# Latent attention heads: VectorE's two-input operations read PSUM, four key tiles' denominators move to TensorE, and the order of passes changes

### Which function is being tuned?

```python
c_q = h_t @ W_DQ + b_DQ
c_kv = h_t @ W_DKV + b_DKV
...
q = jnp.concatenate([q_c, q_r], axis=-1)
k = jnp.concatenate([k_c, k_r], axis=-1)
scale = 1.0 / math.sqrt(D_K + D_HR)
scores = jnp.einsum('bhsd,bhtd->bhst', q, k) * scale
attn = jax.nn.softmax(scores, axis=-1)
o = jnp.einsum('bhst,bhtd->bhsd', attn, v_c)
o = o.transpose(0, 2, 1, 3).reshape(b, s, N_HEADS * D_K)
return o @ W_O + b_O
```

### What does the change do?

- VectorE's operations on two inputs that work beside GpSimd's sums now have one of them in PSUM: the division reads the reciprocals in `misc` (they were copied to `osb[1]` by ScalarE, and that copy is gone), `rest_of_keys` reads the keys in the ring, and the maxima `m` and `mrest` lie in a part of `misc`. The ring's pair of a keys pass comes free after `rest_of_keys` rather than after ScalarE's copy.
- `dsum` is gone. The exponentials of key tiles 12 to 15 go to no sum: TensorE multiplies them with ones into `misc` (four more matmuls in `product`). GpSimd adds tiles 0 to 11; in the last head VectorE adds them and GpSimd nothing.
- Per key tile TensorE's order is now two score pairs, two maximum pairs, product; it was two score pairs, a maximum pair, product, a maximum pair.
- The maxima run 10 units ahead rather than 6, and the turning of the maxima (`TURNED`) and the keys (`MAKE`) come four steps earlier.

```diff
-    AHEAD = 6
+    AHEAD = 10
     SUMS = 9
-    MAKE = (17, 21)
-    TURNED = 29
+    MAKE = (13, 17)
+    TURNED = 25
     LAG = 3
     INVERT = (11, 12, 13, 14)
-    BY_DVE = tuple(range(26, S))
+    DIRECT = 12
+    ADDS = DIRECT - 1
...
-        dsum = st.sb("dsum", [P, 2, 2 * CW])
...
-        osb = [st.sb(f"osb{i}", [P, CW]) for i in range(2)]
-        mx, m, mrest = st.sb("mx", [P, NT, 2]), st.sb("m", [P, NT]), st.sb("mrest", [P, NT])
+        osb = st.sb("osb", [P, CW])
+        mx = st.sb("mx", [P, NT, 2])
+        m, mrest = misc[:, P:P + NT], misc[:, P + NT:P + 2 * NT]
...
+        def sums_done(h):
+            return (added_last, 0) if h == LASTH else (added, ADDS * h)
+
         def taken(eng, p, h):
 
-            x = p % 2
-            shares, done = (by_dve, dve_added) if with_dve(h, p) else (by_pool, pool_added)
-            eng.wait_ge(done[x], sums_before(shares, x, h) + max(1, shares[h][x].index(p)))
+            if p // 2 < DIRECT:
+                done, base = sums_done(h)
+                eng.wait_ge(done[p % 2], base + max(1, p // 2))
...
-        freed.update({place["keys", h, x]: (k_copied, 2 * h + x + 1) for h in range(MLA_H) for x in range(2)})
+        freed.update({place["keys", h, x]: (k_rest, 2 * h + x + 1) for h in range(MLA_H) for x in range(2)})
...
-                for h in range(MLA_H):
+                for h in range(LASTH):
                     if h >= 2:
                         pool.wait_ge(z_done, h - 1)
-                    for n in range(1, NT):
+                    for j in range(1, DIRECT):
                         for x in range(2):
-                            if n < len(by_pool[h][x]):
-                                add(pool, psum[h % 2], by_pool, pool_added, n, x, h)
+                            add_pair(pool, h, j, x)
...
-                        pe.wait_ge(z_copied, h - 1)
+                        pe.wait_ge(o_divided, h - 1)
...
+                    if j == DIRECT:
+                        if h:
+                            pe.wait_ge(o_divided, h)
+                        if h + 1 < MLA_H:
+                            pe.wait_ge(m_copied, h + 2)
+                    at = [slot(2 * j + c // 2, h)[:, (c % 2) * CW:(c % 2 + 1) * CW] for c in range(NC)]
+                    if j >= DIRECT:
+                        for c in range(NC):
+                            pe.matmul(misc[DC * c:DC * (c + 1), :], Vt[:, 0, DC:2 * DC], at[c], start=(j == DIRECT), stop=False,
+                                      tile_position=(0, DC * c))
                     for c in range(NC):
-                        at = (c % 2) * CW
-                        ins = pe.matmul(ops[DC * c:DC * (c + 1), :], Vt[:, j, 0:DC],
-                                        slot(2 * j + c // 2, h)[:, at:at + CW], start=(j == 0), stop=(j == NT - 1),
+                        ins = pe.matmul(ops[DC * c:DC * (c + 1), :], Vt[:, j, 0:DC], at[c], start=(j == 0), stop=(j == NT - 1),
                                         tile_position=(0, DC * c))
                     ins.then_inc(pv_done, 1)
                 def denominators(h):
+                    done, base = sums_done(h)
...
+                        pe.wait_ge(done[x], base + ADDS)
...
+                        ins = pe.matmul(misc[DC * c:DC * (c + 1), :], Vt[:, 0, DC:2 * DC],
+                                        psum[h % 2][:, c // 2, (c % 2) * CW:(c % 2 + 1) * CW],
+                                        start=False, stop=True, tile_position=(0, DC * c))
...
-                            for unit in maxima_at(h, p - 1):
+                            for unit in maxima_at(h, p - 1) + maxima_at(h, p):
                                 max_pair(*unit)
                             if p > 1:
                                 product(h, p // 2 - 1)
                             elif h:
                                 product(h - 1, NT - 1)
-                            for unit in maxima_at(h, p):
-                                max_pair(*unit)
                         if h + 2 < MLA_H and p in MAKE:
                             make_keys(h + 2, MAKE.index(p))
-                        if h and p == sums_at(h):
+                        if h and p == SUMS:
...
                     act.wait_ge(k_ready, 2 * n)
+                    act.activation(rough_k[h % 2][0:TRIPLE, at], pair_of(("keys", h, pair))[0:TRIPLE, :], ACT.Identity).then_inc(k_rounded, 1)
                     act.activation(kh[h % 3][:, at], pair_of(("keys", h, pair))[:], ACT.Identity).then_inc(k_copied, 1)
-                    act.wait_ge(k_copied, n)
-                    act.activation(rough_k[h % 2][0:TRIPLE, at], kh[h % 3][0:TRIPLE, at], ACT.Identity).then_inc(k_rounded, 1)
...
-                        if h and p == sums_at(h):
-                            act.wait_ge(z_done, h)
-                            act.wait_ge(o_divided, h - 1)
-                            act.activation(osb[1][:], misc[:], ACT.Identity).then_inc(z_copied, 1)
...
                 def rest_of_keys(h, pair):
                     dve.wait_ge(k_rounded, 2 * h + pair + 1)
                     low = rough_k[h % 2][DC:KC, half_of(pair)]
-                    dve.tensor_tensor(low, kh[h % 3][DC:KC, half_of(pair)], low, ALU.subtract).then_inc(k_rest, 1)
+                    dve.wait_ge(k_copied, 2 * h + pair + 1)
+                    dve.tensor_tensor(low, pair_of(("keys", h, pair))[DC:KC, :], low, ALU.subtract).then_inc(k_rest, 1)
...
-                    ch.link(dve.tensor_reduce(m[:], mx[:], AX.X, ALU.max))
-                    split3(ch, dve, [mparts[:, a, :] for a in range(3)], m[:], mrest[:])
+                    ch.link(dve.tensor_reduce(m, mx[:], AX.X, ALU.max))
+                    split3(ch, dve, [mparts[:, a, :] for a in range(3)], m, mrest)
...
-                def sum_late(h, p):
-                    n = by_dve[h][p % 2].index(p)
-                    if p == min(by_dve[h][0] + by_dve[h][1]) and h:
-                        dve.wait_ge(z_done, h)
-                    if n:
-                        add(dve, dsum, by_dve, dve_added, n, p % 2, h)
-
-                def invert(h, piece, z):
-                    at = slice(piece * CW // 4, (piece + 1) * CW // 4)
-                    dve.reciprocal(osb[1][:, at], z[:, at]).then_inc(o_inverted, 1)
+                def invert(h, piece):
+                    at = misc[:, piece * CW // 4:(piece + 1) * CW // 4]
+                    dve.reciprocal(at, at).then_inc(o_inverted, 1)
 
                 def divide(h):
                     dve.wait_ge(o_inverted, 4 * (h + 1))
                     dve.wait_ge(o_copied, h + 1)
-                    dve.tensor_tensor(osb[0][:], osb[0][:], osb[1][:], ALU.mult).then_inc(o_divided, 1)
+                    dve.tensor_tensor(osb[:], misc[:], osb[:], ALU.mult).then_inc(o_divided, 1)
 
...
+                dve.wait_ge(tilt_copied, 1)
                 split_max(0)
...
-                        old_h, old_p = (S * h + p - LAG) // S, (S * h + p - LAG) % S
-                        if old_h >= 0 and with_dve(old_h, old_p):
-                            sum_late(old_h, old_p)
-                        if h + 2 < MLA_H and p - LAG in MAKE:
-                            rest_of_keys(h + 2, MAKE.index(p - LAG))
+                        if h == LASTH and LAG <= p < 2 * DIRECT + LAG and (p - LAG) // 2:
+                            add_pair(dve, h, (p - LAG) // 2, (p - LAG) % 2)
+                        if h + 2 < MLA_H and p - 1 in MAKE:
+                            rest_of_keys(h + 2, MAKE.index(p - 1))
                         if h and p in INVERT:
                             if p == INVERT[0]:
-                                dve.wait_ge(z_copied, h)
-                            invert(h - 1, INVERT.index(p), osb[1])
...
-                for p in range(S - LAG, S):
-                    sum_late(LASTH, p)
                 dve.wait_ge(z_done, MLA_H)
                 for piece in range(4):
-                    invert(LASTH, piece, misc)
+                    invert(LASTH, piece)
```

More of the change, by code:

```diff
@@ L2350, in latent_head_loop @@
         (k_ready, k_copied, k_rounded, k_rest, sc_ready, ex_done, pv_done, z_done, mx_ready, mx_taken, m_split,
-         m_turned, m_copied, o_copied, z_copied, o_out, dve_done, dve_cleared) = (st.sem(n) for n in (
+         m_turned, m_copied, o_copied, o_out, dve_done, dve_cleared) = (st.sem(n) for n in (
              "k_ready", "k_copied", "k_rounded", "k_rest", "sc_ready", "ex_done", "pv_done", "z_done",
-             "mx_ready", "mx_taken", "m_split", "m_turned", "m_copied", "o_copied", "z_copied", "o_out", "dve_done", "dve_cleared"))
+             "mx_ready", "mx_taken", "m_split", "m_turned", "m_copied", "o_copied", "o_out", "dve_done", "dve_cleared"))
         tilt_ready, tilt_split_done, tilt_split, tilt_turned, tilt_scaled, tilt_copied = (st.sem(n) for n in (
@@ L2356, in latent_head_loop @@
         o_inverted, o_divided, o_late = st.sem("o_inverted"), st.sem("o_divided"), st.sem("o_late")
-        pool_added = [st.sem(f"pool_added{i}") for i in range(2)]
```

(53 more changed lines are left out.)

### What did one profiled run look like?

How to read it: one execution, slowest core, us unless ns; L and a number is a source line. 1 busy time by engine, 2 the same in 40 slices (tenths; PEclk the granted TensorE clock), 3 DMA queues, 4 the chain that set the end, 5 groups by cost and what they waited for, 6 DMA issues and landing times. The chain is left out here.

```text
span 4428.2 us, 84879 instructions
## 1 busy us (share of the span) xinstructions
PE 3597.8 (81%) x32357; PEld 1601.8 (36%) x32361; DVE 3120.5 (70%) x4379; ACT 2522.2 (57%) x4851; POOL 1220.2 (28%) x1196
## 2 busy tenths in 40 slices
PE   5769997744787877787999998868995789999957
PEld 4523333723121211332222222445664612222237
DVE  6567774467777777657999994534995489999933
ACT  3436665463244444432888887434543448888844
POOL 2610000522465666300000000034893500000016
PEclk7879999876788888786999999878997879999979
DMA  3221110200000000002000000050001120000012
GB/s 121 69 80 39 38 40 19 82 28 9 1 3 4 3 6 3 17 1 69 23 31 27 25 31 4 10 122 22 1 1 59 58 73 28 31 29 23 21 53 73
DMA packets 80790, 152.48 MB, mean 34 GB/s; under 512 B 20852, under 2 KB 47108, under 8 KB 79492
## 3 DMA queue, kind: packets, MB, share of 16 engines
q1 hardware_dynamic: 54768, 105.16, 7.4%
q0 software_dynamic: 12704, 22.97, 1.8%
q10 hardware_dynamic: 12916, 18.93, 1.3%
HBM read 103.76 MB, written 31.20 MB: 30 GB/s over the span
## 5 line engine op out<-in xcount | busy, mean ns | idle before, releaser
L1516 DVE TENSOR_REDUCE 55_heads_mx<-55_heads_mps 128x1 f32<-128x1024 f32 x512 | 602.4, 1219 | 49.3 <-PE 55_heads_mps L1366 46.6
L1516 DVE TENSOR_REDUCE 32_heads_mx<-32_heads_mps 128x1 f32<-128x1024 f32 x512 | 602.4, 1219 | 48.1 <-PE 32_heads_mps L1366 45.4
L1486 ACT ACTIVATE 55_heads_p<-55_heads_sps 128x512 f32<-128x512 f32 x1024 | 553.7, 596 | 86.7 <-PE 55_heads_sps L1392 83.3
L1486 ACT ACTIVATE 32_heads_p<-32_heads_sps 128x512 f32<-128x512 f32 x1024 | 553.7, 596 | 86.2 <-PE 32_heads_sps L1392 82.8
L2620 ACT ACTIVATE 21_latent_heads_p<-21_latent_heads_ring,1_latent_heads_tilt_bias 128x1024 f32<-128x1024 f32 x256 | 273.3, 1111 | 325.0 <-PE 21_latent_heads_ring L2508 317.5
L1516 DVE TENSOR_REDUCE 7_heads_mx<-7_heads_mps 128x1 f32<-128x1024 f32 (+7 forms) x384 | 333.5, 908 | 147.2 <-PE 7_heads_mps L1374 101.4
L2656 DVE TENSOR_REDUCE 21_latent_heads_mx<-21_latent_heads_ring 128x1 f32<-128x1024 f32 x256 | 305.7, 1217 | 177.0 <-PE 21_latent_heads_ring L2485 175.4
L2428 POOL TENSOR_TENSOR 21_latent_heads_psum<-21_latent_heads_psum,21_latent_heads_p 128x1024 f32<-128x1024 f32 x164 | 391.8, 2425 | 59.6 <-ACT 21_latent_heads_p L2620 58.4
L1486 ACT ACTIVATE 7_heads_p<-7_heads_sps 128x512 f32<-128x512 f32 (+3 forms) x640 | 308.1, 533 | 155.5 <-PE 7_heads_sps L1395 116.0
L1392 PE MATMUL 55_heads_sps<-51_head_rows_qs,51_head_rows_ks 123*32 123x512 bf16 x4096 | 314.4, 383 | 8.8 <-ACT 55_heads_p L1486 5.0
L1392 PE MATMUL 32_heads_sps<-30_head_rows_qs,30_head_rows_ks 123*32 123x512 bf16 x4096 | 314.4, 383 | 8.3 <-ACT 32_heads_p L1486 5.0
(11 more groups left out here) (1218 smaller groups left out, 6851.8 us busy)
## 6 DMA issues: line engine op xcount, KB each, us to landing
3_routed_experts<-in_L0f_experts SPq DMA_DIRECT2D x8, 514.0 KB
9_routed_experts<-in_L0f_experts SPq DMA_DIRECT2D x8, 514.0 KB, 7.2
50_routed_experts<-in_L3f_experts SPq DMA_DIRECT2D x8, 514.0 KB
57_routed_experts<-in_L3f_experts SPq DMA_DIRECT2D x8, 514.0 KB
38_hale_masks_qs<-scratch_q_parts SPq DMA_DIRECT2D x11, 288.0 KB
38_hale_masks_ks<-scratch_k_parts SPq DMA_DIRECT2D x33, 96.0 KB
yT<-scratch_results SPq DMA_DIRECT2D x12, 256.0 KB, 6.0
y<-scratch_results ACTq DMA_DIRECT2D x12, 256.0 KB, 6.8
```

Source lines behind the costliest of these rows:

```text
L1486: act.activation(pslot[x % PS][:, 0:CW - off], sps[e % SB][:, 0:CW - off], ACT.Exp, scale=SCALE / 2).then_inc(ex_done, 1)
L1516: dve.tensor_reduce(mx[h % 2][:, i, half:half + 1], mps[x % 2][:, 0:w], AX.X, ALU.max).then_inc(mx_taken, 1)
```

### How fast was the old version?

| What | Value |
|---|---|
| Median of 3 runs | 4424.98 us (4416.88 to 4426.57) |
| The profiled execution: its own time / its span | 4430.03 us / 4428.2 us |
| The latent heads stage in the trace | about 1090 to 1835 us |
| First score matmul of the first head (L2503) | 1157.0 us |
| First score matmul of the fourth head (L2503) | 1424.32 us |
| TensorE, VectorE, ScalarE, GpSimd busy in 1337 to 1427 us | 70.80, 65.30, 38.91, 57.36 us |
| Granted TensorE clock in that stretch | 0.86 of full speed |
| GpSimd's adds L2428, mean of one | 2425 ns |

### What was predicted before the run?

TensorE was taken to set the pace, with three stops per head. Gains of 24 us less costs of 3, 8 and 3 us: net 10 us a head, 70 us in seven, plus 10 at the last: 80 us off, 4345 us (4285 to 4400).

### What happened to the run time?

The edit saved 2.5% of the run time.

| Kernel | Median | Ratio to the kernel before, 95% interval |
|---|---|---|
| before | 4425.77 us (4416.88 to 4432.4) | |
| changed | 4315.78 us (4302.6 to 4319.61) | 0.9747 (0.972 to 0.9775) |

The change takes 110 us off. All of it lies in this stage. Heads 0 to 6 began at 1157.0 us and head 7 at 1779.03 us before, so one took 88.9 us; they begin at 1161.75 and 1677.73 us now, 73.7 us each. That is 106 us in seven heads. Head 7 (to TensorE's last denominators) took 56.9 us and takes 45.7 us, 11 us less; the start-up is 5 us longer. Why it is longer was not taken apart: the four maximum pairs more that lie ahead of the first score aren't enough to explain it, as with the early turn alone, which makes the same four, the first score began at 1155.69 us.

A forecast was written before the change was run, and what follows sets the result against it.

The forecast's parts named there:

- The division costs under 1 us with an input in PSUM: VectorE's division beside GpSimd's adds: with an input in PSUM, under 1 us instead of 9510 ns.
- the division might keep its wait: Rival: one PSUM input doesn't free the division, the 9.5 us stay, costs outweigh the hidden DMA: 4450 us; chance slower 0.08.
- That takes 11 us from a head: VectorE's division, for which TensorE's ring stands still: an input in PSUM takes some 11 us from a head.
- the other two-input work 3 us: The split of the maxima and VectorE's other two-input operations: the change gives 3 us a head.
- Turning the maxima earlier hides the DMA, 6 us a head: TensorE's scores waiting for the next head's maxima: turning four steps earlier hides their DMA, 6 us a head.
- The new order loses about 0.5 us in each key tile, 8 us a head: TensorE's second maximum pair awaits the first score pair's bank: about 0.5 us lost in each of 16 key tiles, 8 us.
- Holding the keys' banks longer costs 3 us a head: The ring's bank pair of the keys is held longer, which costs 3 us a head.
- the four key tiles summed by TensorE 3 us: Four direct key tiles on TensorE add 4 times 1.06 us less one denominator pass: 3 us a head.
- A clock that no longer falls is worth perhaps 4 us: TensorE's clock no longer falls behind the stops: a gain of perhaps 4 us a head.
- 10 us at the last head: Last head: VectorE no longer shares SBUF with GpSimd and the sums end early, some 10 us more gained.

### Why was the prediction right, and which term was small?

The forecast was 4345 us (4285 to 4400) and faster; measured were 4315.78 us. The main cause is that VectorE's two-input operations (and the split's casts) no longer read only SBUF beside GpSimd's adds. There the first long one of nearly every head waited until GpSimd's unbroken run of adds was over, and TensorE with it. With the division, the keys' subtraction and the split of the maxima reading PSUM, and neither the new order nor the new sums nor the early turn, the kernel took 4324.28 us against 4422.4 us: 98 us.

- **The division costs under 1 us with an input in PSUM.** Right: 9510 ns became 690 ns. The Trainium skill, SBUF — State Buffer, section Who interferes with whom, says that a VectorE instruction with at most one SBUF input, outside the two-port modes, doesn't contend with GpSimd. The traces agree: 690 ns with one input in PSUM, 11.70 us with both in SBUF. That the division might keep its wait, which would have made the kernel slower, didn't happen.
- **That takes 11 us from a head, and the other two-input work 3 us.** In this the prediction's step was too simple: the stop (9.40 us in the head of before that was read) doesn't belong to the division, but to whichever operation on SBUF alone meets the run first. With the division alone moved to PSUM the kernel gained 13 us in all, not 77: the keys' subtraction four steps later then took 12.81 us beside the same run of adds. The forecast sum stood because the change moves all of these operations.
- **Turning the maxima earlier hides the DMA, 6 us a head.** Right in the changed kernel (42.0 us of waits became 3.4 us). Alone on the kernel before it gave 17 us in all, as four instead of two of the split's five operations then met an add of GpSimd and TensorE stopped for 7.32 us instead of 2.86 us.
- **The new order loses about 0.5 us in each key tile, 8 us a head.** Right: TensorE waits 0.68 us before the second maximum pair, and its cycle for a key tile is 4.11 us. With the old order put back the cycle was 3.58 us and the kernel took 4264.26 us: the order costs 46 to 52 us, 7 us a head. The order is thus a loss within a change that wins.
- **Holding the keys' banks longer costs 3 us a head, the four key tiles summed by TensorE 3 us.** 4.2 us (2 waits of 2.09 us) and 2.6 us (four times 0.88 us, less one pass of denominators), read from the timeline of the changed kernel. Neither was tried alone.
- **A clock that no longer falls is worth perhaps 4 us.** This is the term that was too small. In the head of before that was read, the clock granted was half (1.2 GHz) in three stretches, each right behind a stop:

The kernel before, stretches behind the division's stop and behind the split's, then behind the DMA's (start:end, length; busy us of TensorE, weight loads, VectorE, ScalarE, GpSimd; granted clock, DMA share, GB/s):
```profile
1382.00:1391.00 9.00, 9.00 (x32) 2.37 (x36) 3.80 (x4) 2.23 (x2) 4.65 (x2) 0.50 0.12 30
...
1411.00:1415.00 4.00, 4.00 (x17) 0.55 (x14) 1.75 (x2) 1.11 (x1) 0.00 (x0) 0.57 0.02 4
```
```profile
1335.00:1340.00 5.00, 5.00 (x24) 0.73 (x20) 1.39 (x2) 2.72 (x3) 0.00 (x0) 0.52 0.02 4
```
TensorE was busy all through them, at 0.50 for 9 us, 0.57 for 4 us and 0.52 for 5 us: 4.5 + 1.7 + 2.4 = 8.6 us of its work lost, where 4 us had been put. The changed kernel holds 1.00 in heads 1 to 4. Once in head 0 and twice in head 5 its clock still fell to half for 3 to 4 us, with a wait of 2.09 us for the keys' banks just before; the same wait in heads 1 to 4 left it at 1.00. The Trainium skill, TensorE: Matmul & The Clock Gate, Part 1, describes a gate that passes half or all of the clock's pulses by how busy the array has been of late; these rows agree, as each stretch at the half clock stands behind a stop, and in heads 1 to 4 of the changed kernel, where the long stops are gone, none is left.

The balance of a head: the stops of 9.40, 2.86 and 5.46 us and 8.6 us of clock are 26.3 us; the order, the keys' banks and the four key tiles summed by TensorE take back 7 + 4.2 + 2.6 = 13.8 us, which leaves 12.5 us. Measured were 15.2 us (88.9 to 73.7 us); the other 2.7 us weren't taken apart. The prediction had 10 us a head, and 10 us at the last head, where 11 us came. So it fell 5.2 us a head short: the clock was worth 4.6 us more than put, the stops 2.3 us less (17.7 for 20), and the rest is what wasn't taken apart.

How the early turn, the sums made by TensorE and the last head's sums on VectorE share the rest was not tried. With the PSUM operands alone the kernel took 4324 us, with these parts beside them and the old order 4264 us, so together they are worth 60 us (64 us by the ratios to the kernel before).

### What carries over to other kernels?

Look for every VectorE operation with two SBUF inputs that runs beside a long row of GpSimd work, and move them all; moving the longest alone only hands the stop to the next (13 us for one, 98 us for all). A stop's price depends on GpSimd's lag at that point: the same division on two SBUF inputs cost 20 us in the slower order and 47 us in the faster, so an order should be judged again after the operands have been moved. With a ring of three bank pairs (each matmul pass waits until the pass three before it is read), put the long work (here the product, 1.06 us) where the wait for the reader of the bank would be.

### What did the runs show of the hardware?

A VectorE operation with two SBUF inputs often doesn't come in between two of GpSimd's adds when these follow each other without a pause. The division took 11.70 us beside 14 adds of 2.31 us and ended 0.55 us after the last; in the other traces such operations took 2.12, 6.95, 8.69 and 12.81 us, each to the end of the run. But this is not a rule without exceptions: the subtraction at 1399.98 us in the kernel before (1.55 us, and its like in four other heads) and the division of head 4 with the old order (0.79 us) came in between two adds, and GpSimd's next add took 3.33 and 2.83 us instead of 2.35 us. Which of the two happens isn't explained by the size of the operation (the keys' subtraction did both) nor by its place within GpSimd's add (the division at 2.1 us into one took 10.00 us in one head and 0.79 us in another). The cause stays open.

A cast with one input, in SBUF, waits as well: the split's L598 took 1746 ns on average before and 174 ns with its input in PSUM. Mostly it waited for one add (1.93 us, 2.36 us), and once, with only the division moved, for five and the end of another (11.61 us).

The Trainium skill, SBUF — State Buffer, section Who interferes with whom, says that who issues first gets the shared pair (of SBUF ports) for the whole instruction. By that rule alone the wait would be what is left of one add, 2.31 us at most, if VectorE came next. The split's operations and the subtraction of 1.55 us agree. The division of 11.70 us doesn't: it let the rest of one add and four whole ones pass.
